# Low-rank down projection: A's hi and lo halves as one stationary block of 64 columns

## The edit

A's hi and lo halves of one group now lie beside each other as one stationary block of 64 columns. One product of 128 streamed columns (act_hi, act_lo) against it makes all four sums: 44 products a chunk where there were 88. Two groups use the two halves of TensorE's columns (rows 0 to 63 and 64 to 127 of the bank), the other two the same rows at further columns of the bank. The sum lo times lo, which was left out before, is now made and added. `t_d_lanes` adds four parts where it added two, on rows of 32 with both groups of a half at once: 16 instructions before, 16 after, with 128 elements a partition where there were 64. t_d and t_d_hi are placed elsewhere in `gact`, and `t_gu_rows` gets a wait for the `tst_d` of the chunk before.

```diff
-        a_d = sb("a_d", [P, 2, CB, R, KF], F16)
+        a_d = sb("a_d", [P, GRP, 2, RT, KF], F16)
...
-                for k in range(KF):
-                    K = P if k < KF - 1 else FL
-                    for h in (0, 1) if k == 0 else (1, 0):
-                        for g in range(GRP):
-                            own = slice(g * TG, (g + 1) * TG)
-                            to = bank[g * RT:(g + 1) * RT, 0:2 * TG]
-                            a = a_d[0:K, h, 2 * g:2 * g + 2, :, k].rearrange("p b r -> p (b r)")
-                            if h == 0:
-                                mm = pe.matmul(to, a, act_both[0:K, :, k, own], start=(k == 0), stop=(k == KF - 1))
-                            else:
-                                pe.matmul(to[:, 0:TG], a, act_hi[0:K, k, own], start=False, stop=False)
+                for a in range(GRP // 2):
+                    for k in range(KF):
+                        K = P if k < KF - 1 else FL
+                        for j in range(2):
+                            g = 2 * a + j
+                            mm = pe.matmul(bank[j * TG:(j + 1) * TG, a * 2 * TG:(a + 1) * 2 * TG],
+                                           a_d[0:K, g, :, :, k].rearrange("p h m -> p (h m)"),
+                                           act_both[0:K, :, k, g * TG:(g + 1) * TG],
+                                           start=(k == 0), stop=(k == KF - 1))
...
                 if s == 0:
+                    if not isinstance(i, int) or i > 1:
+                        dve.wait_ge(s_tstd, i)
...
                 dve.wait_ge(s_td, i + 1)
-                v.tensor_copy(t_d, bank[:, TG:2 * TG]).then_inc(s_tlod, 1)
-                dve.wait_ge(s_tlod, i + 1)
-                v.tensor_tensor(t_d, bank[:, 0:TG], t_d, ALU.add).then_inc(s_tsumd, 1)
+                parts = bank[:, 0:GRP * TG].rearrange("p (a h n) -> p a h n", a=GRP // 2, h=2)
+                halves = [slice(j * TG, j * TG + RT) for j in range(2)]
+                for rows in halves:
+                    made = v.tensor_copy(t_d[rows], parts[rows.stop:rows.stop + RT, :, 0])
+                made.then_inc(s_tlod, 1)
+                for h in range(2):
+                    for n, rows in enumerate(halves):
+                        dve.wait_ge(s_tlod, 2 * i + h + 1)
+                        made = v.tensor_tensor(t_d[rows], parts[rows, :, 1 - h], t_d[rows], ALU.add)
+                    made.then_inc(*((s_tlod, 1) if h == 0 else (s_tsumd, 1)))
                 dve.wait_ge(s_tsumd, i + 1)
-                v.scalar_tensor_tensor(out=t_d, in0=t_d, scalar=T_UNSCALE, in1=mask_d[:, :],
-                                       op0=ALU.mult, op1=ALU.mult).then_inc(s_tmd, 1)
+                for rows in halves:
+                    own = mask_d[rows, :].unsqueeze(1).broadcast_to([RT, 2, TG])
+                    made = v.scalar_tensor_tensor(out=t_d[rows], in0=t_d[rows], scalar=T_UNSCALE, in1=own,
+                                                  op0=ALU.mult, op1=ALU.mult)
+                made.then_inc(s_tmd, 1)
                 dve.wait_ge(s_tmd, i + 1)
-                v.tensor_copy(t_d_hi, t_d).then_inc(s_tdhi, 1)
+                for rows in halves:
+                    made = v.tensor_copy(t_d_hi[rows], t_d[rows])
+                made.then_inc(s_tdhi, 1)
                 dve.wait_ge(s_tdhi, i + 1)
-                for g in range(GRP):
-                    rows = slice(g * RT, (g + 1) * RT)
-                    v.tensor_copy(tst_d[0:RT, g], t_d_hi[rows])
-                    v.tensor_copy(tst_d[RT:2 * RT, g], t_d_hi[rows])
-                    last = v.tensor_tensor(tst_d[2 * RT:3 * RT, g], t_d[rows], t_d_hi[rows], ALU.subtract)
+                for j, rows in enumerate(halves):
+                    lanes = tst_d[:, :, :].rearrange("p (a j) n -> p j a n", j=2)[:, j]
+                    v.tensor_copy(lanes[0:RT], t_d_hi[rows])
+                    v.tensor_copy(lanes[RT:2 * RT], t_d_hi[rows])
+                    last = v.tensor_tensor(lanes[2 * RT:3 * RT], t_d[rows], t_d_hi[rows], ALU.subtract)
                 last.then_inc(s_tstd, 1)
```

More of the change, by code:

```diff
@@ L128, in adaln_ffn @@
         t_gu = t_f32[:, 0:n_gu].rearrange("p (s b m) -> p s b m", s=TILES, b=2)
[L130 to L134, removed]
+        texp_gu = t_f16[:, 2 * n_gu:(2 + LANES) * n_gu].rearrange("p (s c m l) -> p s c m l", s=TILES, c=G2, l=LANES)
+        at = (2 + LANES) * n_gu // 2
+        t_d = t_f32[:, at:at + 2 * TG].rearrange("p (a n) -> p a n", a=2)
+        t_d_hi = t_f16[:, 0:2 * TG].rearrange("p (a n) -> p a n", a=2)
+        assert at + 2 * TG <= 2 * CH and 2 * TG <= 2 * n_gu
         tst_gu = sb("tst_gu", [LR, TILES, G2, 2, TG], F16)
@@ L1085, in a_d_hi @@
                     act.wait_ge(s_td, i)
-                nc.scalar.activation(a_d[:, 0].rearrange("p b r k -> p (b r k)"), qhT_area[:, :],
-                                     ACT.Copy, scale=W_SCALE).then_inc(s_ad_hi, 1)
+                nc.scalar.activation(a_d[:, :, 0].rearrange("p g m k -> p g (m k)"),
+                                     qhT_area[:, :].rearrange("p (g n) -> p g n", g=GRP), ACT.Copy, scale=W_SCALE).then_inc(s_ad_hi, 1)
             def b_hi_first(part):
@@ L1347, in a_d_lo @@
                 dve.wait_ge(s_ad_hi, i + 1)
-                lo_half(a_d[:, 1].rearrange("p b r k -> p (b r k)"), qhT_area[:, :], W_SCALE,
-                        a_d[:, 0].rearrange("p b r k -> p (b r k)")).then_inc(s_ad_lo, 1)
+                hi, lo = [a_d[:, :, h].rearrange("p g m k -> p g (m k)") for h in range(2)]
+                lo_half(lo, qhT_area[:, :].rearrange("p (g n) -> p g n", g=GRP), W_SCALE, hi).then_inc(s_ad_lo, 1)
             def b_lo_part(made, c0, c1):
```

## The program it belongs to

```python
gate = lora_add(x @ W_gate.T, x, A_gate, B_gate)
up   = lora_add(x @ W_up.T,   x, A_up,   B_up)
act  = silu(gate) * up
down = lora_add(act @ W_down.T, act, A_down, B_down)
# lora_add(base, inp, A, B): t = einsum('bri,bni->bnr', A[e], inp); base + 0.5 * einsum('bor,bnr->bno', B[e], t)
return x + ffn_ternary(down)      # bitlinear(relu(g)**2 * u)
```

## Where the time went without the edit

| what | before |
|---|---|
| median of 3 runs | 1030.24 us (1029.39 to 1031.99) |
| the profiled execution's own time | 1031.28 us |
| its span in the trace | 1029.5 us |
| TensorE (PE) busy | 1005.9 us, 98% |
| VectorE (DVE) busy | 617.5 us, 60% |
| ScalarE (ACT) busy | 374.1 us, 36% |
| share of PE in the chain that ended last | 88% |
| granted TensorE clock | 0.998 of full speed |

### Profiler output for the unedited kernel

One profiled execution on the slowest core, in us unless ns is written; L12 is line 12 of the kernel. 1 busy time (PEld: TensorE's weight loads), 2 busy tenths in 40 slices (PEclk: granted clock), 3 DMA queues, 4 the chain that ended last, 5 costly groups with the idle time before them and its releaser, 6 DMA issues.

```text
span 1029.5 us, 25643 instructions
## 1 busy us (share of the span) xinstructions
PE 1005.9 (98%) x9915; PEld 700.5 (68%) x9971; DVE 617.5 (60%) x1373; ACT 374.1 (36%) x503; POOL 140.4 (14%) x104
## 2 busy tenths in 40 slices
PE   8899999999999999999999999999999999999997
PEld 6767776758677685766848667586776858668443
DVE  5766558773736638365582745738366383653586
ACT  4526554622415133241431514224151332412274
POOL 1213020201101011110101102011010111101050
PEclk9999999999999999999999999999999999999999
DMA  8988969555444444643346344454444446430323
GB/s 289 324 290 243 262 194 253 148 138 150 128 129 145 110 120 131 157 145 93 106 141 174 117 100 130 136 148 127 130 144 110 119 131 156 145 95 20 82 70 103
DMA packets 147021, 152.65 MB, mean 148 GB/s; under 512 B 80257, under 2 KB 119810, under 8 KB 145058
## 3 DMA queue, kind: packets, MB, share of 16 engines
q1 hardware_dynamic: 134098, 128.10, 44.8%
q10 hardware_dynamic: 12880, 23.96, 7.2%
HBM read 86.31 MB, written 8.39 MB: 92 GB/s over the span
## 4 chain that ended last, share of the span: by engine, by line
PE 88%; DVE 4%; DMA 4%; ACT 2%; issue 1%; ACTq 1%; POOL 0%; SPq 0%; DVEq 0%
PE ps_o L655 10%; PE ps_o L656 10%; PE ps_o L657 10%; PE ps_u L954 6%; PE ps_g L655 5%; PE ps_g L657 5%; PE ps_g L656 5%; PE ps_u L656 5%; PE ps_u L655 5%; PE ps_u L657 5%; PE ps_u L788 5%; PE ps_g L786 4%; PE ps_g L937 1%; PE ps_o L788 1%; PE ps_g L704 1%; PE ps_u L704 1%
## 5 line engine op out<-in xcount | busy, mean ns | idle before, releaser
L1734 POOL TENSOR_TENSOR act_area<-gact,act_area 128x512 f16<-128x512 f32 x96 | 121.0, 1260 | 828.5 <-DVE act_area L1454 828.5
L1450 DVE SCALAR_TENSOR_TENSOR gact<-ps_u,gact 128x512 f32<-128x512 f32 x62 | 42.8, 690 | 176.3 <-ACT gact L1143 176.3
L655 PE MATMUL ps_g<-x_hi,w_gu_hi 128*128 128x256 f16 x496 | 135.5, 273 | 1.9 <-DVE gact L1450 1.9
L657 PE MATMUL ps_g<-x_hi,w_gu_lo 128*128 128x256 f16 x496 | 135.5, 273 | 0.0
L656 PE MATMUL ps_g<-x_lo,w_gu_hi 128*128 128x256 f16 x496 | 135.5, 273 | 0.0
L655 PE MATMUL ps_o<-wd_both,act_area 128*128 128x512 f16 (+1 forms) x352 | 133.7, 380 | 0.0
L655 PE MATMUL ps_u<-x_hi,w_gu_hi 128*128 128x256 f16 x488 | 133.6, 274 | 0.0
L656 PE MATMUL ps_u<-x_lo,w_gu_hi 128*128 128x256 f16 x488 | 133.5, 274 | 0.0
L657 PE MATMUL ps_u<-x_hi,w_gu_lo 128*128 128x256 f16 x488 | 133.5, 273 | 0.0
L657 PE MATMUL ps_o<-wd_both,act_area 128*128 128x512 f16 (+1 forms) x352 | 133.4, 379 | 0.0
L656 PE MATMUL ps_o<-wd_both,act_area 128*128 128x512 f16 (+1 forms) x352 | 133.3, 379 | 0.0
(11 more groups left out here) (269 smaller groups left out, 1968.0 us busy)
## 6 DMA issues: line engine op xcount, KB each, us to landing
b_raw<-in_b_all SPq DMA_DIRECT2D x120, 204.0 KB, 3.9
b_gu<-b_hi SPq DMA_DIRECT2D x30, 688.0 KB, 5.6
qhT_area<-in_a_d_all SPq DMA_DIRECT2D x128, 88.0 KB, 2.1
b_gu<-b_lo SPq DMA_DIRECT2D x15, 688.0 KB, 7.4
x_stage<-in_xc SPq DMA_DIRECT2D x15, 512.0 KB, 3.5
xres<-in_x SPq DMA_DIRECT2D x28, 256.0 KB, 2.7
out<-xres SPq DMA_DIRECT2D x28, 256.0 KB, 2.4
x_stage<-in_a_gu_all SPq DMA_DIRECT2D x104, 64.0 KB, 2.6
```

Source lines behind the costliest of these rows:

```text
L655: pe.matmul(psum_out, l_hi, r_hi, start=first, stop=False)
L657: return pe.matmul(psum_out, l_lo, r_hi, start=False, stop=last)
L1450: made = v.scalar_tensor_tensor(out=gate, in0=up, scalar=gate_unscale * ACT_SCALE, in1=gate, op0=ALU.mult, op1=ALU.mult)
L1734: nc.gpsimd.tensor_tensor(act_lo[0:M, 2 * p:2 * p + n].rearrange("p a n -> p (a n)"), gact[0:M, p % 2, 0:n].rearrange("p a n -> p (a n)"), ...
```

## On the chip

Run time went up by 1.4%.

| | before | after |
|---|---|---|
| median | 1030.62 us (1029.39 to 1031.99, 4 runs) | 1045.11 us (1043.98 to 1046.47, 4 runs) |
| ratio, 95% interval | | 1.0136 (1.0115 to 1.0156) |
| span of the profiled run | 1029.5 us | 1042.2 us |
| 44 or 88 products, one steady chunk | 1.49 us | 2.50 us |
| `t_d_lanes`, one steady chunk | 3.41 us | 4.42 us |

A forecast was written before the change was run, and what follows sets the result against it. TensorE was taken to bound the kernel. Minus 1.6 to 4 us from shorter products, plus 2.2 us of waits and up to 1 us in steady chunks came to about nothing: 1030.2 us, range 1027.4 to 1033.4.

The forecast's parts named there:

- what a load costs: In `lora_a_down`, the strided load of 64 stationary columns, at twice 0.015 us, would make the stage 1.35 us if it limits.
- The pace of the stream: In `lora_a_down`, 128 streamed columns cost about 0.055 us, so 22 pairs take 1.2 us a chunk.
- VectorE's work between the products and the low-rank sum of down: `t_d_lanes` on VectorE grows from 3.41 us to an estimated 4.5 us a chunk, 1.1 us more.
- costs where TensorE already waited for the block it makes: In two chunks where `down_lora` waits for `tst_d`, the 1.1 us comes out in full, about 2.2 us together.
- The way named as the strongest to the slower side: `t_d_lanes` grows 1.5 us, so 12 steady chunks begin 0.3 us late behind `output`: about 1034.5 us; chance of slower 0.2.

## Looking back

### Why the prediction was wrong

**Main cause.** The change makes one stationary block of 64 columns out of two of 32, but leaves the columns 22 bytes apart in memory, and lets two loads of stationary columns go at a time where four went. The loads set the pace: the 44 products take 2.50 us a chunk where 88 took 1.49 us, 1.0 us more in each of 16 chunks, and all of it on TensorE, which bounds the kernel. With the 64 columns stored side by side and nothing else of the products changed, they take 1.27 us and the kernel 1029.49 us instead of 1045.11, beside 1030.53 for the kernel before. In that version the streamed columns and the longer work of VectorE are as in the change, so neither of these is the main cause.

**The step that failed: what a load costs.** The prediction named the load of strided columns as a possible limit, and priced it as twice the 15 ns between two of the old products: 30 ns for 64 columns, which it gave as 1.35 us for 44 (44 times 30 ns is 1.32). By that term the stage would have become shorter; it measured 2.50 us. But 15 ns was not what a load took. Four of them, in four groups of 32 columns, went side by side, and an inner tile of eight products took 0.121 us, two loads in each group, so a load of 32 strided columns held its own group for 60 ns, 1.9 ns a column. In halves there are only two such groups: 64 columns hold one for 114 ns, 1.8 ns a column, and 22 pairs take 2.5 us. The number of columns loaded stayed at 2816 a chunk, and the groups that share them went from four to two. That this is what doubled the cost is worked out from the pace and from the starts of the loads in the two traces; no run loads blocks of 32 in two groups only. The Trainium skill's page TensorEngine Tiling (Array Packing), section Key Properties, says that different tiles can run weight loads and matmuls in parallel; the traces agree, with two loads of 64 in 114 ns and four of 32 in 60 ns.

**What in the load was slow.** It is how far apart the columns lie. Streaming only 64 instead of 128 columns against the same loads left the stage at 2.47 us, so it is the load and not the stream. At 8 bytes between columns the stage took 1.38 us, at 16 bytes 2.69, at 22 bytes 2.50, and with the columns side by side 1.27. The record of a load of 64 columns was 110 ns long with the columns side by side and 204 ns at 22 bytes. The Trainium skill's page SBUF — State Buffer, section Door 1: The DMA port swizzle, tells of lines of 16 bytes that want at least two hits each. The stage agrees on the place of the step, between 8 and 16 bytes. The same section of the Trainium skill also says that 8 bf16, which are as wide as float16, can be strided for free; the measurement decides against it, as 8 elements are 16 bytes and cost in full (2.69 us). No distance between 8 and 16 bytes was run, so that lines of 16 bytes are the reason is a match and not shown.

**What held, and what did not happen.** The pace of the stream was put at 0.055 us for a pair of 128 columns. The version with the columns side by side reaches 0.058, and gains 0.25 us a chunk of 62.49, where the prediction expected 0.1 to 0.25 us from the change as it is. VectorE's work between the products and the low-rank sum of down (`t_d_lanes`) was put at 4.5 us and took 4.42. The prediction said that this costs where TensorE already waited for the block it makes, and 2.2 us there. The wait went from 0.8 to 2.1 us in the same two chunks, 1.3 us more, and steady chunks did not wait. Lengthening that work alone in the old kernel by 1.1 us brought 2.2 us of wait, but 1031.74 us against 1030.53, 1.2 us more and not clear of noise, with steady chunks unchanged. The way named as the strongest to the slower side, that the next chunk would begin late behind the freeing of its bank, did not happen: even with the columns side by side, where TensorE comes there sooner, the bank was free 0.29 us ahead. So the prediction did think of a slower kernel, but by the wrong mechanism: it put 1034.5 us on that, and the measured time is 11.7 us above its range of 1027.4 to 1033.4 us.

**How it adds up.** The traces give 14.65 us from the first low-rank sum of down to the last (908.79 us after, 894.14 before), beside 14.5 us between the medians. The 15 stages in between are 1.0 us longer each, 15.1 us; the wait for VectorE's block in the third chunk grows by 0.3 us; and a wait of 0.4 us behind the third stage is gone, as TensorE now comes there later. That is 15.0 us. The first chunk has the same 1.0 us and a wait that is 1.0 us longer, yet its low-rank sum comes 2.0 us earlier after the change. In the profiled execution of the kernel before, the granted clock was 0.50 for 3.4 us in that start-up. Such a stretch made steady chunks of another run 1.6 us longer. What else of the start-up belongs to the change and what to the run was not told apart.

### What to carry to other kernels

Before two stationary blocks are merged into a wider one, read two things from the trace: how many column groups load at a time, and how the columns lie in memory. Where loads set the pace, the interval between products is a load's cost divided by the groups that work side by side. In this kernel the same total of columns in halves instead of quarters took 114 ns where it took 60. The test is a layout in which the columns of a product are neighbours: it took the old kernel, with its 88 products, to 1023.4 us, ratio 0.9922, where the 44 products with the same layout reached 1029.49 us. Count the streamed columns that follow one another too: 2112 a chunk in four groups, 2816 in two halves.

### What the runs showed of the hardware

- A pair of loads of 64 float16 columns, one in each half of TensorE's columns, took 122 ns at 16 bytes between columns and 114 ns at 22 bytes (2.69 and 2.50 us over 22 pairs). At 8 bytes a pair took 63 ns and with the columns side by side 58 ns, close to the 0.055 us in which 128 columns stream.
- Eight products of 32 stationary columns in four groups took 0.085 us with the columns side by side, 11 ns a product, load and stream, and 0.121 us with the columns 22 bytes apart.
- Writes in small pieces at 16 bytes are dear: ScalarE took 875 ns (median) for 96 float16 elements a partition at 16 bytes from one another, where 704 elements in rows of 16 neighbours took 782 ns.
- A stretch of 3.4 us with the granted clock at 0.50 made a chunk that TensorE bounds 1.6 us longer (65.05 against 63.45 us).
